# Query and key parts of the second projection: transposes by DMA in place of TensorE

### What does this kernel compute?

```python
xn = (x - mu) * rsqrt(var + LN_EPS) * norm_g + norm_b
q = (xn @ Wq).reshape(b, n, h, dh).transpose(0, 2, 1, 3)      # n = 1024, h = 16, dh = 64
k, v = split(x @ Wkv, 2)                                      # the same layout; two null keys go ahead
q = l2norm(q) * q_scale
k = l2norm(k) * k_scale
sim = einsum('bhid,bhjd->bhij', q, k) * 8.0 + slopes * bias   # then causal mask, softmax, @ v, @ Wout
```

### What does the change do?

The high and low parts of queries and keys go from `qp` and `kp` to `qa` and `ka` by a transposing DMA of the SyncE queue, one of 256 KB for each tile of queries and of keys (16 in each half), with two semaphores in turn for each tensor. TensorE's transposes and the copies out of PSUM are gone. `qp` and `kp` have three buffers. The high part of the keys is a ScalarE copy of the scaled float32 keys, no longer a second VectorE scaling out of PSUM. The copies to `qb`, `kb`, `kc` and the doubling in `ka` stay, in another order.

```diff
@@ -1248,7 +1248,7 @@
         pe.wait_ge(s["rows"], 16 * (2 if hf else 3))
         pe.wait_ge(s["q_normed"], NT)
     if n == 0 and k == 1:
-        pe.wait_ge(s["k_hi"], NT)
+        pe.wait_ge(s["k_normed"], NT)
     if n * USES + k >= 2:
 
         pe.wait_ge(s["use_done"], n * USES + k - 1)
...
@@ -1309,6 +1309,12 @@
     v.tensor_tensor(nm[:], nm[:], nmax[:], ALU.min).then_inc(s["nm_ready"], 1)
 
 
+def wait_turned(engine, s, name, tiles):
+
+    for k in tiles:
+        engine.wait_ge(s[f"{name}_done{k % 2}"], 16 * (k // 2) + 16)
+
+
 def divide_b(nc, t, dve, hf, n, half):
 
     v, s = nc.vector, t["sems_b"][hf]
...
@@ -1324,7 +1330,7 @@
 def project_tile(nc, t, pe, hf, i, j):
 
     s, W = t["sems_b"][hf], HALF * DB
-    x, w, done = (("xqT", "wq", "q_normed"), ("xlT", "wk", "k_hi"), ("xlT", "wv", "v_lo"))[j]
+    x, w, done = (("xqT", "wq", "q_normed"), ("xlT", "wk", "k_normed"), ("xlT", "wv", "v_lo"))[j]
     out = (t["psM0"][:, i % 2 * W:(i % 2 + 1) * W], t["psM1"][:, i % 2 * W:(i % 2 + 1) * W], t[f"psO{i % 2}"][:])[j]
     if i >= 2:
 
...
@@ -1352,12 +1358,12 @@
     ss, root, rn = t["ss"], t["root"], t["rn"]
 
     qn, kn, qc = (t["full"][:, 2 * i:2 * i + 2, :].rearrange("p i (h e) -> p i h e", e=DB) for i in range(3))
-    qp = t["hi"][:, 0:4, :].rearrange("p a b -> p (a b)").rearrange("p (i h s e) -> p i h s e", i=2, s=2, e=DB)
-    kp = t["lo"][:, 0:4, :].rearrange("p a b -> p (a b)").rearrange("p (i h s e) -> p i h s e", i=2, s=2, e=DB)
+    parts = [t[n][:].rearrange("p a b -> p (a b)") for n in ("hi", "lo")]
+    qp, kp = (x.rearrange("p (i h s e) -> p i h s e", i=3, s=2, e=DB) for x in parts)
+    q_rows, k_rows = (x.rearrange("p (i w) -> p i w", i=3) for x in parts)
 
     ps = [[t[n][:, i * W:(i + 1) * W].rearrange("p (h e) -> p h e", e=DB) for i in range(2)] for n in ("psM0", "psM1")]
     ps.append([t[n][:].rearrange("p (h e) -> p h e", e=DB) for n in ("psO0", "psO1")])
-    psX = [t[n][:].bitcast(F16).rearrange("p (h e) -> p h e", e=P) for n in ("psS0", "psS1")]
 
     @block.sync
     def _(sp):
...
@@ -1372,64 +1378,59 @@
         sp.dma_start(t["kb"][DB:B_ROWS, :, :], rows).then_inc(s["rows"], 16)
         sp.dma_start(t["kc"][DB:B_M, :, :], rows[0:B_M - DB]).then_inc(s["rows"], 16)
 
+        def turn(k):
+
+            cols = slice(k * P, (k + 1) * P)
+            if k >= 2:
+
+                wait_turned(sp, s, "ka", (k - 2,))
+                wait_turned(sp, s, "qa", (k - 2,))
+            sp.wait_ge(s["k_lo"], k + 1)
+            sp.dma_start_transpose(t["ka"][:, :, cols], k_rows[:, k % 3, :]).then_inc(s[f"ka_done{k % 2}"], 16)
+            sp.wait_ge(s["q_lo"], k + 1)
+            sp.dma_start_transpose(t["qa"][:, :, cols], q_rows[:, k % 3, :]).then_inc(s[f"qa_done{k % 2}"], 16)
+
+        def move(i):
+
+            cols = slice(i * 2 * P, (i + 1) * 2 * P)
+            wait_turned(sp, s, "ka", (2 * i, 2 * i + 1))
+            if i < NT // 2 - 1:
+                sp.dma_start(t["kc"][0:DB, :, cols], t["ka"][0:DB, :, cols]).then_inc(s[f"rows{i}"], 16)
+            sp.dma_start(t["kb"][0:DB, :, cols], t["ka"][DB:P, :, cols]).then_inc(s["k_lo_moved"], 16)
+            if i < NT // 2 - 1:
+                wait_turned(sp, s, "qa", (2 * i, 2 * i + 1))
+                sp.dma_start(t["qb"][0:DB, :, cols], t["qa"][0:DB, :, cols]).then_inc(s[f"rows{i}"], 16)
+
         def double(i):
 
             cols = slice(i * 2 * P, (i + 1) * 2 * P)
             sp.wait_ge(s["k_lo_moved"], 16 * i + 16)
             sp.dma_start(t["ka"][DB:P, :, cols], t["ka"][0:DB, :, cols]).then_inc(s["k_hi_doubled"], 16)
 
-        for i in range(NT // 2):
-
-            cols = slice(i * 2 * P, (i + 1) * 2 * P)
-            if i < NT // 2 - 1:
-                sp.wait_ge(s["qa_done"], 2 * i + 2)
-                sp.dma_start(t["qb"][0:DB, :, cols], t["qa"][0:DB, :, cols]).then_inc(s[f"rows{i}"], 16)
-            if i > 0:
-                double(i - 1)
-            sp.wait_ge(s["ka_done"], 2 * i + 2)
-            if i < NT // 2 - 1:
-                sp.dma_start(t["kc"][0:DB, :, cols], t["ka"][0:DB, :, cols]).then_inc(s[f"rows{i}"], 16)
-            sp.dma_start(t["kb"][0:DB, :, cols], t["ka"][DB:P, :, cols]).then_inc(s["k_lo_moved"], 16)
+        for k in range(NT):
+            turn(k)
+            if k >= 2 and k % 2 == 0:
+                move(k // 2 - 1)
+            if k >= 3 and k % 2:
+                double(k // 2 - 1)
+        move(NT // 2 - 1)
         double(NT // 2 - 1)
 
     @block.tensor
     def _(pe):
-        m = nc.tensor
-        def turn(k, j):
-
-            pe.wait_ge(s[("q_lo", "k_lo")[j]], k + 1)
-            if k > 0:
-                pe.wait_ge(s[("qa_done", "ka_done")[j]], k)
-            for n in range(HALF):
-                src = (qp, kp)[j][:, k % 2, n, :, :].rearrange("p s e -> p (s e)")
-                ins = m.transpose(psX[j][:, n, :], src, t["identh"][:])
-            ins.then_inc(s[("qa_turned", "ka_turned")[j]], 1)
-
-        for j in range(2 if hf else 0, 3):
-            project_tile(nc, t, pe, hf, 0, j)
-        for i in range(NT + 1):
+        for i in range(NT):
             for j in range(3):
-                if i >= 2 and j < 2:
-                    turn(i - 2, j)
-                if i + 1 < NT:
-                    project_tile(nc, t, pe, hf, i + 1, j)
-        max_scores_b(nc, t, pe, hf, 0, 0)
-        turn(NT - 1, 1)
-        turn(NT - 1, 0)
-        max_scores_b(nc, t, pe, hf, 0, 1)
-        max_scores_b(nc, t, pe, hf, 0, 2)
+                if i or not hf or j == 2:
+                    project_tile(nc, t, pe, hf, i, j)
+        for k in range(3):
+            max_scores_b(nc, t, pe, hf, 0, k)
 
     @block.scalar
     def _(act):
         a = nc.scalar
-        def take_turned(k, j):
-            n = ("qa", "ka")[j]
-            act.wait_ge(s[n + "_turned"], k + 1)
-            a.activation(t[n][:, :, k * P:(k + 1) * P], psX[j][:], ACT.Copy).then_inc(s[n + "_done"], 1)
-
         def copy_query_rows(k):
 
-            act.wait_ge(s["qa_done"], k + 1)
+            wait_turned(act, s, "qa", (k,))
             cols = slice(k * P, (k + 1) * P)
             a.activation(t["qb"][0:DB, :, cols], t["qa"][0:DB, :, cols], ACT.Copy).then_inc(s["rows_q"], 1)
 
...
@@ -1437,36 +1438,31 @@
             act.wait_ge(s["proj"], i * 3 + 3)
             a.activation(t["v1"][:, i, :, 0:DB], ps[2][i % 2][:], ACT.Copy).then_inc(s["v_hi"], 1)
 
-        for i in range(NT + 2):
-            if i < NT:
-                for j, name in enumerate(("q_sq", "k_sq")):
-                    act.wait_ge(s["proj"], i * 3 + j + 1)
-                    if i >= 2:
-
-                        act.wait_ge(s["summed"], (i - 2) * 2 + j + 1)
-                    a.activation(sq[:, i % 2, j], ps[j][i % 2][:], ACT.Square).then_inc(s[name], 1)
-            if 3 <= i <= NT and i % 2:
-                take_turned(i - 3, 1)
-            if 0 < i < NT:
+        def split(k):
+            for source, to, ready, moved, name in ((kn, kp, "k_normed", "ka", "k_hi"), (qc, qp, "q_scaled", "qa", "q_hi")):
+                act.wait_ge(s[ready], k + 1)
+                if k >= 3:
+
+                    wait_turned(act, s, moved, (k - 3,))
+                a.activation(to[:, k % 3, :, 0, :], source[:, k % 2], ACT.Copy).then_inc(s[name], 1)
+
+        for i in range(NT):
+            for j, name in enumerate(("q_sq", "k_sq")):
+                act.wait_ge(s["proj"], i * 3 + j + 1)
+                if i >= 2:
+
+                    act.wait_ge(s["summed"], (i - 2) * 2 + j + 1)
+                a.activation(sq[:, i % 2, j], ps[j][i % 2][:], ACT.Square).then_inc(s[name], 1)
+            if i > 0:
                 take_values(i)
-            if 1 <= i <= NT:
-                k = i - 1
-
-                if k == NT - 1:
-                    take_turned(k - 1, 0)
-                act.wait_ge(s["q_scaled"], k + 1)
-                if k >= 2:
-                    act.wait_ge(s["qa_turned"], k - 1)
-                a.activation(qp[:, k % 2, :, 0, :], qc[:, k % 2], ACT.Copy).then_inc(s["q_hi"], 1)
-            if i < NT:
-                act.wait_ge(s["summed"], i * 2 + 2)
-                a.activation(root[:, i % 2], ss[:, i % 2], ACT.Sqrt).then_inc(s["rooted"], 1)
+                split(i - 1)
+            act.wait_ge(s["summed"], i * 2 + 2)
+            a.activation(root[:, i % 2], ss[:, i % 2], ACT.Sqrt).then_inc(s["rooted"], 1)
             if i == 0:
                 take_values(i)
-            if i >= 2 and i != NT:
-                take_turned(i - 2, 0)
-            if i >= NT:
-                copy_query_rows(i - 2)
+        split(NT - 1)
+        for k in (NT - 2, NT - 1):
+            copy_query_rows(k)
 
     @block.gpsimd
     def _(pool):
...
@@ -1478,12 +1474,12 @@
                 k = i - 1
 
                 pool.wait_ge(s["k_hi"], k + 1)
-                g.tensor_tensor(kp[:, k % 2, :, 1, :], kn[:, k % 2], kp[:, k % 2, :, 0, :], ALU.subtract)\
```

(35 more changed lines are left out.)

### What did one profiled run look like?

How to read it: one execution, slowest core, us unless ns; L and a number is a source line. 1 busy time by engine, 2 the same in 40 slices (tenths; PEclk the granted TensorE clock), 3 DMA queues, 4 the chain that set the end, 5 groups by cost and what they waited for, 6 DMA issues and landing times. The chain is left out here.

```text
span 630.0 us, 15781 instructions; the slowest of 8 cores (624.2 to 630.0 us)
## 1 busy us (share of the span) xinstructions
PE 530.6 (84%) x6254; PEld 326.7 (52%) x6254; DVE 466.8 (74%) x869; ACT 420.0 (67%) x823; POOL 292.8 (46%) x381
## 2 busy tenths in 40 slices
PE   3258998999899877878876999998868899999976
PEld 2112232232233333454443988986437789889844
DVE  4597899998999014765996789876995588896365
ACT  2502788787878852545763788888874488889542
POOL 4120454554455530613761565654780255655163
PEclk9655899998999988797895899999997999999968
DMA  4485101000000009204363000002165000000600
GB/s 115 153 143 165 42 7 37 3 2 2 2 3 7 2 1 295 106 2 79 59 115 71 2 3 4 4 4 52 27 114 104 3 3 4 4 4 4 240 28 18
DMA packets 28282, 32.02 MB, mean 51 GB/s; under 512 B 6317, under 2 KB 23863, under 8 KB 27455
## 3 DMA queue, kind: packets, MB, share of 16 engines
q1 hardware_dynamic: 28209, 31.01, 20.0%
HBM read 21.63 MB, written 1.84 MB: 37 GB/s over the span
## 5 line engine op out<-in xcount | busy, mean ns | idle before, releaser
L912 ACT ACTIVATE aa_prob<-aa_psS 128x512 f32<-128x512 f32 x256 | 139.9, 598 | 56.6 <-PE aa_psS L1027 55.0
L930 DVE TENSOR_REDUCE aa_mx<-aa_psM 128x2 f32<-128x1024 f32 x128 | 148.5, 1220 | 17.2 <-PE aa_psM L1034 16.3
L1728 ACT ACTIVATE tb_hi<-b_psS 128x512 f16<-128x512 f32 x144 | 88.1, 612 | 34.5 <-PE b_psS L1620 30.2
L1783 POOL TENSOR_TENSOR tb_lo<-tb_full,tb_hi 128x512 f16<-128x512 f32 x64 | 73.9, 1156 | 72.9 <-ACT tb_full L1728 72.2
L1300 DVE TENSOR_REDUCE tb_nm<-b_psM 128x1 f32<-128x512 f32 (+7 forms) x128 | 92.0, 753 | 18.3 <-PE b_psM L1272 11.8
L1034 PE MATMUL aa_psM<-aa_k,aa_q 48*128 48x512 bf16 x256 | 77.7, 433 | 23.8 <-DVE aa_mx L930 12.2
L1619 PE MATMUL b_psS<-tb_qa,tb_ka 128*128 128x128 f16 x576 | 89.9, 223 | 2.4 <-DMA tb_qb<-tb_turned 0.5
L870 POOL TENSOR_TENSOR aa_prob<-aa_prob,aa_near 128x256 f32<-128x256 f32 x64 | 46.8, 731 | 93.4 <-ACT aa_prob L912 93.2
L1620 PE MATMUL b_psS<-tb_qb,tb_kb 94*128 94x128 f16 x576 | 89.7, 223 | 0.0
L1728 ACT ACTIVATE tb_full<-b_psS 128x512 f32<-128x512 f32 x144 | 88.2, 613 | 0.0
L1027 PE MATMUL aa_psS<-aa_q,aa_k 51*128 51x512 bf16 x256 | 81.9, 398 | 3.9 <-DMA aa_q<-aa_mT 3.9
(11 more groups left out here) (253 smaller groups left out, 1079.1 us busy)
## 6 DMA issues: line engine op xcount, KB each, us to landing
tw<-in_tw_dram SPq DMA_DIRECT2D x2, 2048.0 KB, 12.9
perm<-in_perm_dram SPq DMA_DIRECT2D x1, 2048.0 KB, 10.7
tb_kb<-tb_ka SPq DMA_DIRECT2D x8, 256.0 KB, 4.7
tb_ka<-tb_ka SPq DMA_DIRECT2D x8, 256.0 KB, 4.3
tb_qa<-in_tw_dram SPq DMA_DIRECT2D x1, 2048.0 KB, 10.1
tb_ka<-in_tw_dram SPq DMA_DIRECT2D x1, 2048.0 KB, 16.2
parts<-pa_parts SPq DMA_DIRECT2D x6, 256.0 KB, 2.6
tb_qb<-tb_qa SPq DMA_DIRECT2D x6, 256.0 KB, 3.5
```

Source lines behind the costliest of these rows:

```text
L912: nc.scalar.activation(prob[:, kb % 4, h, half * 512:half * 512 + 512], psS[(at * 4 + 2 * half + h) % 3][:], ACT.Exp).then_inc(exp_done, 1)
L930: v.tensor_reduce(mx[:, tile % 2, :, tile // 2], psM[which][:].rearrange("p (h q) -> p h q", h=2), AX.X, ALU.max, negate=True).then_inc(us ...
L1728: a.activation(to[:, r, :], psS[(par + u) % 2][:], ACT.Exp).then_inc(s["exp_done"], 1)
L1783: p.tensor_tensor(lo[:, r, :], full[:, r, :], hi[:, r, :], ALU.subtract).then_inc(s["lo_pool"], 1)
```

### How long did it take before?

| what | value |
|---|---|
| median time | 631.39 us (628.81 to 632.73, 3 runs) |
| the profiled execution's own time | 631.94 us |
| its span, slowest core (core 5) | 630.0 us |
| PE busy | 530.6 us (84%) |
| DVE (VectorE) busy | 466.8 us (74%) |
| ACT (ScalarE) busy | 420.0 us (67%) |
| POOL (GpSimd) busy | 292.8 us (46%) |
| hardware DMA queue | 31.01 MB, 20.0% of 16 engines' span |

### What happened to the run time?

Slower: a run takes 2.3% more time than it did.

The changed kernel takes 646.44 us (median of 4 runs, 645.16 to 648.26), against 631.86 us for the kernel before in the same comparison: a ratio of 1.0228, 95% interval 1.0203 to 1.0253. It is slower by about 14.6 us.

What follows compares the result with a forecast made beforehand. The prediction took the second projection's DMA chain as the bound: between +5 us a half (full-rate transposes plus guessed waits) and +23 (half rate), it took +14, +28 in all, for 659 us, 80% range 624 to 708.

Steps and rivals of the forecast that it cites:

- VectorE loses about 1 us a tile, and GpSimd is the next limit at 3.6 us: Second projection, tiles of about 4.4 us: VectorE sheds about 1 us; GpSimd's three passes, 3.6 us a tile, limit next.
- The end of the DMA chain is the end of the stage: Second projection: first scores wait for every copy, the last of keys landing right before them; each transpose precedes its copies.
- The transposes run between the full rate of the queue and half of it, so +14 us a half: Second projection's DMA queue: middle taken between +5 and +23 us a half, giving +14 a half, +28 in all.
- the full rate: Transposes at about 180 GB/s: 44 us of DMA from 297 us, ending at 341; 348 with guessed waits, +5 a half.
- 47 + 20 us: A half's DMA time from the first tile: transposes at half the rate, 47 us, plus fourteen copies, some 20 us.
- the branch of half the rate: Transposes in the second projection's DMA queue at half the rate: the chain ends near 366 us, +23 us a half.
- The fear behind the half rate: Transposes, with runs of 256 bytes instead of 512, might go at half the queue's rate, +23 us a half.
- A guessed 7 us of waits between transposes and copies: Second projection's DMA chain at the full rate: guessed waits move its end from 341 to 348 us, +5 us a half.

### Why was the prediction right, and where it was off?

**The main cause.** "Stage" is here the stretch of a half from the load of the key rows to the first scores. Sixteen more DMAs of 256 KB in each half make SyncE's DMA queue the longest line of work of the stage: 11 to 12 us for a pair of tiles, where the other engines, faster by the change, need 6.9 us. The engines finish their tiles and then stand nearly idle from 325 to 340 us, and TensorE waits about 10 us for the query rows of the third pair of tiles, where it waited about 1 us for key rows before. The first scores come 6.9 us later in the first half and 8.9 us later in the second (54.6 to 61.5 and 60.0 to 68.9 us). These 15.8 us are the loss; the attention between the two stages takes as long as it did (92.0 and 92.5 us).

The queue's bytes make most of it. Plain copies of the same bytes in place of the transposes gave back only 0.7 us in the first half and 2.3 in the second, and with the copies behind the transposes cut to an eighth in the second half (3.2 MB less), the transposes untouched, that half fell to 58.9 us, 1.1 us shorter than before the change. A second limit lies close behind: in the second half, transposes of half the bytes gave back 3.7 us, and plain copies of half the bytes 8.2 of the 8.9 us. I take it to be the time that each transpose holds SyncE, since the transposes of half the bytes held it as long as the full ones while the DMA share was down to 0.85; no run parts this from what else a transposing DMA may cost.

**VectorE loses about 1 us a tile, and GpSimd is the next limit at 3.6 us: right.** A tile went from 4.5 to 3.46 us, and GpSimd was busy for the whole of the stretch from 300 to 320 us. Nothing of it reaches the end, because the queue is longer still.

**"The end of the DMA chain is the end of the stage": right that a DMA sets the end, wrong in which one.** The forecast took the last copy of the keys for the end. What TensorE waited for was the third pair's query rows: it got them 50.5 us after the key rows' issue instead of 44.0 (slowest cores). Behind them come the row maxima, 11.7 us up to the first scores in the first half, and 19.7 us with output work between them in the second. The last copy of the keys was issued 6.6 and 15.7 us ahead of the first scores, and in the first half of the slowest core it landed 3.2 us ahead of them. Before the change, too, 12.6 us lay between the two in the second half.

**The transposes run between the full rate of the queue and half of it, so +14 us a half: this term was too large.** The forecast gave +5 us a half for the full rate and +23 for half, and took the middle. (For half the rate, 47 + 20 us from 297 us end at 364 us and not near 366, which makes +21 and a middle of +13.) The queue kept its rate: from 300 to 345 us of the changed kernel it moved 7.93 MB, 177 GB/s, where some 180 GB/s when busy were estimated before the change. While only transposes were in it (second half of core 0, 452.2 to 454.4 us), it moved 198 GB/s. So the branch of half the rate was not real, and the measured +6.9 and +8.9 us lie near the other one. The forecast was 659 us (+28) and the time 646.44 us (+14.6), the right way, inside the range of 624 to 708, and with the loss forecast at about twice its size. The fear behind the half rate was runs of 256 bytes instead of 512, and plain copies in runs of 256 bytes, mixed with the others, moved 195 GB/s. The Trainium skill (DMA: Bandwidth & Descriptors, Specifications) asks for at least 512 bytes for full line rate; at 195 GB/s no loss from runs of 256 shows here. The same page of the Trainium skill (Latency and other measured facts) gives 261 GB/s for a DMA transpose with a non-contiguous middle dimension, measured on one kernel; the trace has 187 GB/s over 20 us of the second half for a queue in which transposes and copies are mixed, and the measurement decides.

**A guessed 7 us of waits between transposes and copies: the size was fair, the cause another.** Between them there was hardly a wait: from 312.55 to 336.22 us SyncE's issues sum to 22.5 of 23.7 us. A copy mostly holds it 0.6 us and a transpose 1.2 to 1.3 us in an empty queue, and a transpose 1.3 to 3.2 us in the full one. The forecast had no term for that, nor for the row maxima behind the third pair's rows. At the full rate alone its sum ended at 341 us, 2 us ahead of the old end, so the whole +5 of that branch came from this guess; that it lies near the measured +6.9 is in part luck.

**What was ruled out.** The keys' high part on ScalarE isn't the cause: back on VectorE the stages took 62.2 and 67.0 us.

**What stays open.** With the keys turned by TensorE again and only the queries by DMA, the stages were still 59.8 and 65.2 us. The queue was 62% used over the whole stage, but its share was 0.83 to 1.12 while TensorE waited. The third pair's copies issued earlier brought 57.8 and 64.7 us. The remaining 3.2 and 4.7 us over the kernel before lie in the wait for the third pair's query rows, which come 46.7 and 45.0 us after the key rows' issue instead of 43.6 and 40.7; whether the full queue alone delays them, or also that kernel's new order of work between ScalarE, GpSimd and TensorE, no run shows. Nor was it examined why the second half loses 2 us more than the first.

### What carries over to other kernels?

Before work is moved from an engine to DMA, read the DMA share of that very stage and not the average: the queue was 20% used over the kernel and 59.5% in 22 us of the stage, and some 23 us of added transfers had to fit into what was left. The same holds within a stage: 62% over all of it hid a queue that was full where the wait was. Count for each queue two sums, the bytes over its busy rate and the time its issues hold the issuing engine; when both are close to the stage's length, cutting one alone shows little. Look for the transfer that an engine waits for, as the last one of the chain need not be it. Where transfers turn data that further transfers then copy, look at the copies too: here 3.2 MB less of copies gave back 10.0 us, and 2.1 MB less of transposes 3.7 us.

### What did the runs show of the hardware that I had not expected?

- A transposing DMA held SyncE for 1.2 to 1.3 us in an otherwise empty queue, whether it moved 256 KB (128 x 1024 float16) or 128 KB (128 x 512); a plain copy of either size held it 0.6 to 0.7 us. Right behind three full copies, the transpose of 128 KB took 2.6 us to issue, and a plain copy of 128 KB in its place 0.8 to 1.2 us. In a full queue a plain copy of 256 KB held SyncE for up to 2.1 us.
- Runs of 256 bytes between places in SBUF did not lower the queue's rate: 195 GB/s with half of the bytes in such runs, against some 180 GB/s when busy with runs of 512, an estimate from 2.35 MB in 22 us at a share of 59.5%. Transposes alone moved 198 GB/s at a DMA share of 1.04.
- TensorE ran no matmul from 320 to 325 us of the changed kernel, and its granted clock was 0.50 (the lower level, 1.2 GHz) from 325 to 355 us; it was 0.94 in the next 5 us, after 5 us in which TensorE was busy for 4.54. Before the change the stretch at 0.50 ran from 330 to 350 us. The mean clock of the slowest core was 0.901 before and 0.886 after.
